# Graph attention, last stage: a node's own values transposed into their own PSUM bank and added by VectorE, and one-hots built by four scalar comparisons

## The diff under test

The own values no longer accumulate into the bank of the gathered sum. TensorE transposes them (a transpose instead of a multiplication with the identity) into a bank `own_ps`; ScalarE copies the gathered sum as before and raises `mean_copied`; VectorE then adds `own_ps` to that copy, in two new operations a tile, and raises `mean_t_ready`. The two halves kc = 0 and kc = 1 now share one bank for the sum and one for the own values, so TensorE waits for the add of the half before. The one-hot is built by four `tensor_scalar` operations with a float32 scalar per partition, where it was one `tensor_tensor` with two broadcast operands; `slot_lane` is stored as float32 for it.

```diff
-        slot_lane = sb("slot_lane", [P, NT * ROWS], F16)
+        slot_lane = sb("slot_lane", [P, NT * ROWS])
...
-            mean_ps = [...(f"e_mean_ps{kc}", [P, TILE], F32)) for kc in range(KC)]
+            mean_ps = ...("e_mean_ps", [P, TILE], F32))
+            own_ps = ...("e_own_ps", [P, TILE], F32))
...
# ScalarE
-        nc.scalar.activation(mean_t[u][:, kc, :], mean_ps[kc][:, :], ACT.Copy).then_inc(mean_t_ready, 1)
+        nc.scalar.activation(mean_t[u][:, kc, :], mean_ps[:, :], ACT.Copy).then_inc(mean_copied, 1)
...
# TensorE, mean(at, kc)
-                    wait_past(pe, mean_t_ready, t * 2 + (kc - 1))
+                    wait_past(pe, mean_t_ready, t * 2 + kc)
                     for j in range(ROWS):
-                        nc.tensor.matmul(mean_ps[kc][:, j * P:(j + 1) * P], kv[w][:, j, D + kc * P:D + (kc + 1) * P], hot[w][:, j, :],
-                                         start=True, stop=False)
-                        last = nc.tensor.matmul(mean_ps[kc][:, j * P:(j + 1) * P], mine[w][:, j, kc * P:(kc + 1) * P],
-                                                ident[:, :], start=False, stop=True)
+                        nc.tensor.matmul(mean_ps[:, j * P:(j + 1) * P], kv[w][:, j, D + kc * P:D + (kc + 1) * P], hot[w][:, j, :],
+                                         start=True, stop=True)
+                    for j in range(ROWS):
+                        last = nc.tensor.transpose(own_ps[:, j * P:(j + 1) * P], mine[w][:, j, kc * P:(kc + 1) * P], ident[:, :])
                     last.then_inc(mean_ready, 1)
...
# VectorE
+                def add_own(at, kc):
+                    t, u = ring_tile(at), at[1] % 2
+                    dve.wait_ge(mean_copied, t * 2 + (kc + 1))
+                    v.tensor_tensor(mean_t[u][:, kc, :], own_ps[:, :], mean_t[u][:, kc, :], ALU.add).then_inc(mean_t_ready, 1)
...
-                        v.tensor_tensor(hot_h[s][:, :, :], lane[:, 0:P].unsqueeze(1).to_broadcast([P, ROWS, P]),
-                                        slot_lane[:, bass.ds(t * ROWS, ROWS)].unsqueeze(2).to_broadcast([P, ROWS, P]),
-                                        ALU.is_equal).then_inc(hot_h_ready, 1)
+                        for j in range(ROWS):
+                            last = v.tensor_scalar(hot_h[s][:, j, :], lane[:, 0:P], slot_lane[:, bass.ds(t * ROWS + j, 1)], None, ALU.is_equal)
+                        last.then_inc(hot_h_ready, 1)
...
# after attention(at(2)), before the rank of at(0)
+                    if at(3) is not None:
+                        add_own(at(3), 0)
...
# after layered(at(1)), before the second result half of at(4)
+                    if at(3) is not None:
+                        add_own(at(3), 1)
                     if at(4) is not None:
                         result(at(4), 1)
```

More of the change, by code:

```diff
@@ L2007, in build @@
             small_ps = part.enter_context(nc.psum_tensor("e_small_ps", [P, 512], F32))
-            mean_ps = [part.enter_context(nc.psum_tensor(f"e_mean_ps{kc}", [P, TILE], F32)) for kc in range(KC)]
+            mean_ps = part.enter_context(nc.psum_tensor("e_mean_ps", [P, TILE], F32))
+            own_ps = part.enter_context(nc.psum_tensor("e_own_ps", [P, TILE], F32))
             out_ps = part.enter_context(nc.psum_tensor("e_out_ps", [P, 2, D], F32))
@@ L2046, in build @@
             mean_t_ready = sem("e_mean_t_ready")
+            mean_copied = sem("e_mean_copied")
             product_ready = sem("e_product_ready")
```

## What the kernel has to compute

```python
def attention(x, row, col, Wq, bq, Wk, bk, Wv, bv, Wo, bo):
    q = (x @ Wq + bq).reshape(n, DH, H) * scaling
    k = (x @ Wk + bk).reshape(n, DH, H)
    v = (x @ Wv + bv).reshape(n, DH, H)
    s = jnp.einsum('edh,edh->eh', q[row], k[col])
    m = jax.ops.segment_max(s, row, num_segments=n)
    e = jnp.exp(s - m[row])
    z = jax.ops.segment_sum(e, row, num_segments=n)
    a = e / z[row]
    out = jax.ops.segment_sum(a[:, None, :] * v[col], row, num_segments=n)
    return out.reshape(n, -1) @ Wo + bo
```

## Baseline

| what | value |
|---|---|
| median of three runs | 3624.57 us |
| profiled execution, its own time | 3623.14 us |
| its span in the trace | 3621.4 us |
| granted TensorE clock, 3000 to 3300 us | 1.00 of full |
| busy in those 300 us: TensorE matmul / its weight loads | 300.00 / 278.63 us |
| VectorE / ScalarE / GpSimd | 273.07 / 253.80 / 165.47 us |
| tiles in those 300 us | about 26.4 (one in about 11.37 us) |
| share of 16 DMA engines there | 0.68 |

### One profiled run, no edit

One profiled execution on the slowest core, in us unless ns is written; L12 is line 12 of the kernel. 1 busy time (PEld: TensorE's weight loads), 2 busy tenths in 40 slices (PEclk: granted clock), 3 DMA queues, 4 the chain that ended last, 5 costly groups with the idle time before them and its releaser, 6 DMA issues. The chain is left out here.

```text
span 3621.4 us, 82681 instructions
## 1 busy us (share of the span) xinstructions
PE 3184.8 (88%) x20978; PEld 2588.6 (71%) x20978; DVE 2899.1 (80%) x7768; ACT 2650.9 (73%) x7851; POOL 1951.9 (54%) x1649
## 2 busy tenths in 40 slices
PE   0399999799998259999999999965999999999998
PEld 0244444477776148888888888855999999999998
DVE  7788888677872448888888888866999999999996
ACT  0388888599999257777777777734888888888887
POOL 0244444155550367777777777734555555555552
PEclk6699999899999679999999999987999999999999
DMA  1255555488888258888888888845666666666663
GB/s 33 72 199 201 198 202 198 155 309 308 307 308 324 76 206 306 306 306 306 304 306 305 306 306 306 314 165 196 230 236 235 236 234 234 236 234 235 232 232 111
DMA packets 335120, 861.23 MB, mean 238 GB/s; under 512 B 97962, under 2 KB 152401, under 8 KB 322506
## 3 DMA queue, kind: packets, MB, share of 16 engines
q1 hardware_dynamic: 241082, 678.75, 52.6%
q10 hardware_dynamic: 28224, 102.77, 7.0%
q0 software_dynamic: 65744, 78.93, 7.0%
HBM read 521.95 MB, written 416.51 MB: 259 GB/s over the span
## 5 line engine op out<-in xcount | busy, mean ns | idle before, releaser
L2145 ACT ACTIVATE e_mine<-e_mine,e_attention 128x32 f32<-128x32 f32 x3136 | 684.8, 308 | 57.9 <-DVE e_attention L2283 57.6
L1694 PE MATMUL c_qkv_ps<-w_qkv_hi,c_ht_hi 128*128 128x256 f16 x2352 | 642.6, 273 | 24.0 <-DVE c_q L1715 23.5
L1694 PE MATMUL c_qkv_ps<-w_qkv_lo,c_ht_hi 128*128 128x256 f16 x2352 | 641.6, 273 | 0.0
L1694 PE MATMUL c_qkv_ps<-w_qkv_hi,c_ht_lo 128*128 128x256 f16 x2352 | 641.6, 273 | 0.0
L2100 POOL DMA_INDIRECT e_kv<-kv_table,e_near x392 | 421.0, 1074 | 127.9 <-issue 102.1
L1590 POOL DMA_INDIRECT c_got<-y_table,c_near x392 | 395.0, 1008 | 109.0 <-issue 94.0
L2092 POOL TENSOR_TENSOR e_kv<-e_kv,e_part_of 128x1024 f32<-128x1024 f32 x98 | 188.4, 1922 | 411.2 <-DVE e_part_of L2306 411.2
L2160 PE MATMUL e_out_ps<-w_out,e_mean_t 128*128 128x256 f32 x1568 | 392.9, 380 | 0.0
L835 PE MATMUL a_h_ps<-a_ht,w_t 128*128 128x512 f32 x784 | 360.7, 603 | 29.7 <-ACT h L783 29.4
L1098 PE MATMUL mix_ps<-w_mix,hb 128*128 128x256 f32 x1568 | 358.9, 383 | 26.7 <-ACT hb L1067 26.7
L765 POOL DMA_INDIRECT dst_slots<-dst_word,dst_goal x240 | 233.5, 973 | 266.9 <-ACT a_hn L801 195.7
(11 more groups left out here) (423 smaller groups left out, 8099.9 us busy)
## 6 DMA issues: line engine op xcount, KB each, us to landing
kv_table<-c_kv SPq DMA_DIRECT2D x98, 1024.0 KB, 8.3
h_table<-h ACTq DMA_DIRECT2D x98, 512.0 KB, 2.6
h<-h_table SPq DMA_DIRECT2D x98, 512.0 KB
y_table<-y_out ACTq DMA_DIRECT2D x98, 512.0 KB
agg_table<-agg_out SPq DMA_DIRECT2D x98, 512.0 KB
c_agg<-agg_table SPq DMA_DIRECT2D x98, 512.0 KB
x_table<-c_x SPq DMA_DIRECT2D x98, 512.0 KB
q_table<-c_q SPq DMA_DIRECT2D x98, 512.0 KB, 6.0
```

The lines of the kernel that those rows point to most:

```text
L1694: last = nc.tensor.matmul(into[:, j * D:(j + 1) * D], h[u][:, kc, j * P:(j + 1) * P], wt[:, kc, n * D:(n + 1) * D], start=m == 0, stop=m = ...
L2145: last = nc.scalar.activation(of_head, of_head, ACT.Copy, scale=attention[u][:, j, h, 0:1])
```

## Timing with the edit

New time over old: 1.0201, so slower.

The changed kernel takes 3697.85 us (3696.28 to 3699.29) against 3624.62 us: ratio 1.0201, 95% interval 1.019 to 1.0212. It is 73.2 us slower; 3610 us was forecast.

What follows compares the result with a forecast made beforehand. The prediction took VectorE, with its new wait for ScalarE's copy, to bound the last stage in a loop of 11.2 us; 0.15 us saved a tile, times 98, about 15 us, gave 3610 us, within 3586 to 3634.

Steps and rivals of the forecast that it cites:

- The prediction let only the steady tile change: Last stage: its 98 tiles of about 11.37 us each are all that can move.
- a saving of 0.15 us a tile: Last stage: VectorE's loop of 11.2 us replaces a tile of about 11.37 us; times 98, about 15 us.
- its worst case, 3642 us: Last stage: comparisons 0.24 us apart beside GpSimd, loop of 11.55 us; slower by over 0.2% had chance 0.20.
- Transposes are cheap and TensorE stops being the bound: Last stage, TensorE: eight transposes a tile, 0.13 us each, save about 0.75 us, so TensorE alone needs some 10.6 us.
- The one-hot goes from 1.8 to 0.64 us: Last stage, VectorE: four comparisons 0.16 us apart replace one operation of about 1.8 us, minus 1.15 us a tile.
- A loop through VectorE and ScalarE of 11.2 us: Last stage: 4.64 to ScalarE's second copy, two operations of 0.60, one-hots 0.64, 3.2 to the weights, 1.43 to attention.
- the forecast's own way to end slower: Last stage: comparisons 0.24 us apart beside GpSimd, loop of 11.55 us, 3642 us; slower by over 0.2% had chance 0.20.
- the whole forecast gain of 15 us: Last stage: 0.15 us saved a tile, times 98 tiles, about 15 us, giving 3610 us.
- The forecast wait of the second add for ScalarE's copy: Last stage: VectorE, ready 4.29 us after attention starts, waits about 0.4 us for ScalarE's second copy, ending at 4.64 us.

Runs made afterwards that it cites:

- one of 302 instructions: The kernel before with only the one-hots built by four scalar comparisons and slot_lane in float32: 3626.23 us, ratio 1.0003.

## Looking back

### Why the kernel became slower, and where the prediction went wrong

The main cause is the loading of code. The last stage's VectorE loop, six tiles long, grew from 266 to 314 instructions, and at the place where it lies each of its 14 jumps back now waits 3.4 us while code of the loop is brought in again. TensorE, idle for 3.8 us at such a jump, is granted 0.55 of its clock for some 3 us afterwards. The number that shows it: with 80 instructions that do nothing put once ahead of the loop, so that its code lies elsewhere, and all of the change kept, the kernel took 3631.24 us instead of 3697.85. And the reverse: with none of the change, but the loop padded to the same length and place, it took 3676.05 us instead of 3625.76. The Trainium skill, page "Runtime: NRT & Kernel Launch", section "Instruction fetch mechanics", says that a taken branch whose target is not in the two pages of code held at the time has to fetch the target's page by DMA before anything goes on; the 71 additional instruction packets, about five for each jump and two of these five inside the 3.4 us, agree. The same section gives the memory as 512 instructions for most engines, refilled in blocks of 256, which it gives as 16 KiB; the packets here are of 8 KB. What the runs show is that a count below 512 is not enough to keep a loop loaded: a turn with 314 instructions in the built program (338 records of VectorE in the trace) reloads at one place and not at another, and one of 302 instructions does not reload where it lies.

Point by point:

- *The prediction let only the steady tile change.* It multiplied a saving of 0.15 us a tile by 98 tiles. It put the 48 additional instructions of VectorE's loop at nothing beyond their execution, without a reason, although instructions are also code that has to be loaded. Nothing in its sum could give 73 us; its worst case, 3642 us, was a slower steady tile. This is the step that failed. In its place the runs showed 14 jumps back at 4.8 us each, 66.6 us, and that decided the sign.
- *Transposes are cheap and TensorE stops being the bound; alone it would need 10.6 us a tile.* Right. Between 2760 and 3560 us TensorE was busy 800 of 800 us before and 745 in the kernel with the code moved by 80, which is 10.6 us a tile. But the freed time was worth nothing.
- *The one-hot goes from 1.8 to 0.64 us.* Mis-sized. Of the 1.80 us, 1.26 passed before GpSimd's multiplication ended, and only about 0.55 came after it, whenever the one-hot had started; it was time standing still more than work. Four comparisons alone, in the kernel before, took 1.79 us together and ended 0.53 us after GpSimd. In the changed kernel the group takes 0.97 us and the old single operation at the same place 0.98, because both start 0.8 us later in GpSimd's multiplication than before. So the rewritten one-hots gave nothing that a run shows, and their extra instructions are three quarters of the loop's growth (36 of 48). The Trainium skill, page "SBUF — State Buffer", section "Who interferes with whom", describes a pair of ports that VectorE and GpSimd hold exclusively, one instruction at a time; the 0.54 and 0.55 us left after GpSimd's end, whatever the wait before it, agree.
- *A loop through VectorE and ScalarE of 11.2 us.* The loop is real, but the forecast made it about 0.2 us too short: its terms add up to 11.16 us, and the steady tile measures 11.37. Two terms make the difference. The four comparisons take 0.89 us from the first start to the masked scores (3107.28 to 3108.17), not 0.64, and the old single operation takes 0.90 there; the forecast's own way to end slower, comparisons 0.24 us apart, is close to that. And the stretch from the masked scores to the weights takes 3.36 us (3108.17 to 3111.53), not 3.2: the chain of waits runs through TensorE there (one-hot, turn, prefix and output product), and VectorE's first residual add waits 0.15 us for it. The second add came 0.19 us sooner than forecast and made up for a part. That the steady tile is as long as before is chance, and with it the whole forecast gain of 15 us is gone.
- *The forecast wait of the second add for ScalarE's copy.* Right in kind: it was forecast at about 0.4 us, with the add 4.69 us after attention. The add started 4.50 us after it (3106.07 - 3101.57), right behind the end of ScalarE's copy (3106.04), so the wait was about 0.2 us.

Without the reloading the change is still no gain: 3631.24 us with the code moved by 80, ratio 1.0017 (1.0007 to 1.0027), and 3628.26 us with the adds and transposes alone, ratio 1.0007 (0.9997 to 1.0016). It exchanged a tile bound by TensorE for one of the same length, bound by a chain through three engines.

What stays open is exactly how length and place decide whether the code stays loaded. Moving the loop by 48 instructions left the reloading and shortened the idle time at each jump from 3.2 to 2.2 us; the kernel took 3674.60 us. Moving it by 80 ended it. It was not separated either how the 1.4 us a jump beyond the gap divide between TensorE's lower clock and the refilling of the pipeline, nor why a jump with the same gap costs 3.6 us in the kernel before with the padded loop.

### What to carry to other kernels

Count the instructions of a software-pipelined loop's body, register operations and waits included, before adding to it: compare the instruction packets of the page before and after, and look for "issue" waits whose number is that of the loop's turns. An instruction that does little is not free if it makes a loop's code reload: 48 more in the loop cost the kernel before 50 us. And a change that looks bad may only lie badly: move the code before judging it. Before pricing an operation by its duration, see whether it overlaps one of another engine that may hold it up; a duration that differs between two places for the same shape can be partly a wait.

### What the runs showed of the hardware that was not expected

- At a jump back whose code has to be loaded again VectorE goes 3.4 us without a record, and each such jump cost this program 3.6 us (the kernel before, padded) or 4.8 us (the changed one). It brought about five packets of 8 KB (0.58 MB in 71 packets), two of them inside the gap.
- 80 instructions more, outside the loop, made the kernel 66.6 us faster; 48 more made it 23 us faster.
- The same float16 comparison of 128x512 takes 0.69 us at the start of the stage, where it meets no multiplication of GpSimd (2477.07 in the kernel before), and 0.98 or 1.80 us where it does; in these two it ends about 0.55 us after GpSimd:

```profile
2477.07 0.69 DVE L2244 TENSOR_TENSOR e_hot_h<-lane,slot_lane 128x512 f16<-128x512 f16 x1
```
